# Feed-forward part of a cross-attention block: layer norm by per-tile statistics in halves, top-4 chain woven into the shared expert, six weight buffers instead of four

**Trace summary.** How to read it: one execution, slowest core, us unless ns; L and a number is a source line. 1 busy time by engine, 2 the same in 40 slices (tenths; PEclk the granted TensorE clock), 3 DMA queues, 4 the chain that set the end, 5 groups by cost and what they waited for, 6 DMA issues and landing times. The chain is left out here.

```text
span 1558.7 us, 65245 instructions
## 1 busy us (share of the span) xinstructions
PE 1394.4 (89%) x29992; PEld 943.8 (61%) x29999; DVE 863.1 (55%) x1287; ACT 714.2 (46%) x1046; POOL 498.8 (32%) x663
## 2 busy tenths in 40 slices
PE   2557999999999999999999999999999736999758
PEld 1412566677676767666677666776667634456317
DVE  5333767666667666666666676666663055114211
ACT  1222466656666656666666666566654211110103
POOL 0013344444444544444544444444431020000000
PEclk9776999999999999999999999999998566999958
DMA  4022333233332233332333332333210191000261
GB/s 100 0 40 60 67 92 68 63 73 73 72 92 63 63 77 70 78 86 63 68 77 67 90 72 63 73 74 73 71 43 3 57 256 28 0 0 5 68 156 48
DMA packets 250353, 104.86 MB, mean 67 GB/s; under 512 B 210208, under 2 KB 241760, under 8 KB 250080
## 3 DMA queue, kind: packets, MB, share of 16 engines
q1 hardware_dynamic: 250080, 100.68, 28.8%
HBM read 95.73 MB, written 4.91 MB: 65 GB/s over the span
## 5 line engine op out<-in xcount | busy, mean ns | idle before, releaser
L712 ACT ACTIVATE a_pt<-score 128x896 f32<-128x896 f32 x384 | 352.3, 918 | 259.4 <-PE score L612 134.4
L612 PE MATMUL score<-a_q_max,a_kT 32*128 32x112 f32 x6144 | 449.6, 285 | 1.6 <-ACT a_pt L712 0.8
L593 PE MATMUL wide<-a_kT,a_q_cur 32*112 32x512 f32 (+1 forms) x1536 | 420.4, 623 | 14.9 <-DVE a_kT L862 7.6
L873 DVE TENSOR_REDUCE a_m_part<-wide 112x2 f32<-112x1024 f32 x256 | 312.5, 1221 | 178.9 <-PE wide L593 174.6
L612 PEld LDWEIGHTS score<-a_q_max,a_kT 32*128 32x128 f32 x6144 | 380.5, 189 | 3.8 <-ACT a_pt L712 3.4
L785 POOL TENSOR_TENSOR a_sq<-kc 128x512 f32<-128x512 f32 x192 | 217.0, 1130 | 443.8 <-ACT kc L726 371.1
L667 PE MATMUL acc<-a_pt,a_v 128*32 128x56 f32 x12288 | 236.5, 218 | 0.8 <-issue 0.8
L593 PEld LDWEIGHTS wide<-a_kT,a_q_cur 32*112 32x112 f32 x1536 | 105.7, 171 | 188.4 <-issue 157.5
L556 PE MATMUL key<-a_yT,wk 128*32 128x512 f32 (+1 forms) x1536 | 202.9, 600 | 16.6 <-DVE a_yT L907 9.7
L875 DVE TENSOR_REDUCE a_m_part<-wide 112x2 f32<-112x920 f32 x128 | 142.6, 1114 | 123.3 <-PE wide L602 121.7
L667 PEld LDWEIGHTS acc<-a_pt,a_v 128*32 128x32 f32 x12288 | 178.0, 111 | 45.7 <-issue 3.5
(11 more groups left out here) (229 smaller groups left out, 1625.0 us busy)
## 6 DMA issues: line engine op xcount, KB each, us to landing
a_r_wide<-a_r_rows SPq DMA_DIRECT2D x256, 175.8 KB
y<-in_ctx_dram SPq DMA_DIRECT2D x128, 184.0 KB
w_up<-in_Wg_dram SPq DMA_DIRECT2D x16, 352.0 KB
w_up<-in_Wu_dram SPq DMA_DIRECT2D x16, 352.0 KB
w_down<-in_Wd_dram SPq DMA_DIRECT2D x16, 352.0 KB
a_r_rows<-a_r SPq DMA_DIRECT2D x96, 23.2 KB, 2.0
y<-in_ctx_dram SPq DMA_DIRECT2D x128, 1.5 KB
y<-in_ctx_dram SPq DMA_DIRECT2D x128, 2.0 KB
```

What stands on the lines that cost most here:

```text
L593: m = pe.matmul(ps[0:PR, j % 2, 0:w], q_cur[n.par][r, g, :], kT[n.par][g][r, c * BANK:c * BANK + w], start=True, stop=True)
L612: m = pe.matmul(score[:, j % 2, k * PR:(k + 1) * PR], kT[it.par][g][r, t * 128:(t + 1) * 128], q_max[g][r, 0, :], start=True, stop=(t < KT ...
L712: act.activation(pt[e % 2][:].rearrange("p j k q -> p j (k q)"), score[:, :, 0:4 * PR], ACT.Exp).then_inc(probs_done, 1)
L873: ins = dve.tensor_reduce(m_part[g][0:PR, pairs, c], ps[0:PR], AX.X, ALU.max)
```

**Starting point.**

- time, median of 3: 1554.95 us (1553.28 to 1556.49)
- the profiled execution: 1560.49 us, its span 1558.7 us
- TensorE busy, all: 1394.4 us (89%)
- VectorE busy, all: 863.1 us (55%)
- ScalarE busy, all: 714.2 us (46%)
- TensorE busy from 1255 to 1275 us: 0.49 of 20 us, granted clock 0.59
- the same, 1295 to 1315 us: 9.35 of 20 us, granted clock 0.54
- the same, 1335 to 1355 us: 20.00 of 20 us, granted clock 1.00
- the same, 1475 to 1495 us: 7.88 of 20 us, granted clock 0.55

**Task.**

```python
x = x + xattn(layernorm(x), ctx_1024, ...)      # 1792 tokens of 256
x = x + ffn(layernorm(x), ...)

def ffn(x):                                      # E, K, CAP = 32, 4, 32; F, FS = 176, 704
    probs = softmax(x @ Wr)
    topw, topi = top_k(probs, K)
    topw = topw / sum(topw)
    shared = silu(x @ Wsg) * (x @ Wsu) @ Wsd * sigmoid(x @ Wse)
    pos = (cumsum(one_hot(topi)) * one_hot(topi)).sum(-1) - 1      # place of a token in its expert
    xe[topi, pos] = x[token] where pos < CAP
    ye = (silu(xe @ Wg) * (xe @ Wu)) @ Wd                          # for each of 32 experts
    return shared + sum over the 4 of ye[topi, pos] * topw
```

**Change tried.** The layer norm's sum, centring, square and second sum over all tiles become `bn_stats` and `bn_aggr` for each tile, and one pass for each tile that subtracts the mean and multiplies. Bias add, residual add, statistics, turning and routing go in two parts, tiles 0 to 7 and 8 to 13. The split of h into bf16 parts moves to GpSimd. The shared expert's first up steps no longer wait for the counting: the instructions of the top-4 chain stand between `silu_up(0)` to `silu_up(7)` on VectorE, the counting matmuls behind up step 7, and ScalarE's two Exp in front of its third Silu. Two buffers for expert weights are added (one pair lies over `ctxT`, which is dead by then); group 4 is issued by SyncE and group 5 by ScalarE at the start of `routed_experts`.

```diff
@@ gpsimd, shared_expert
-            pool.tensor_tensor(x[:], x[:], bo[:].unsqueeze(1).broadcast_to([128, NT, D]), ALU.add).then_inc(bias_added, 1)
+            for n0, n1 in HALVES:          # ((0, 8), (8, NT))
+                pool.tensor_tensor(x[:, n0:n1], x[:, n0:n1], bo[:].unsqueeze(1).broadcast_to([128, n1 - n0, D]), ALU.add).then_inc(bias_added, 1)
             pool.wait_ge(h_ready, 2)
-            pool.tensor_tensor(sh.h_lo[:], h[:], sh.h_hi[:], ALU.subtract).then_inc(h_ready, 1)
+            pool.tensor_copy(sh.h_hi[:], h[:]).then_inc(h_split, 1)
+            pool.wait_ge(h_split, 1)
+            pool.tensor_tensor(sh.h_lo[:], h[:], sh.h_hi[:], ALU.subtract).then_inc(h_split, 1)
@@ tensor, shared_expert
-            pe.wait_ge(h_ready, 1)
-            for k in range(2 * NT):
...
+            for k, (n0, n1) in enumerate(HALVES):
+                pe.wait_ge(h_ready, k + 1)
+                for c in range(2):
+                    for n in range(n0, n1):
+                        at = (c * (n1 - n0) + n - n0) * 128
+                        m = pe.transpose((wide, rest)[k][:, at:at + 128], h[:, n, c * 128:(c + 1) * 128], ident[:])
+                m.then_inc(turned, 1)
...
+            for k, (n0, n1) in enumerate(HALVES):
+                pe.wait_ge(hT_ready, k + 1)
+                for n in range(n0, n1):
...
             def up(s):
+                if s == 1:
+                    pe.wait_ge(logits_ready, 1)
...
             for tg in range(len(GROUPS)):
                 for f in range(FC):
                     up(FC * tg + f)
-                if tg == 0:
-                    pe.wait_ge(place_ready, 1)
+                    if FC * tg + f == COUNT_AT:      # 7
+                        count()
                 if tg:
+                    if tg == 1:
+                        pe.wait_ge(place_ready, 1)
                     down(tg - 1)
@@ scalar, shared_expert
+                if s == 2:
+                    act.wait_ge(top_ready, 1)
+                    act.activation(wtop[:], wtop[:], ACT.Exp).then_inc(exp_done, 1)
+                    act.activation(sig[:], logits[:, :, E], ACT.Exp, scale=-1.0).then_inc(exp_done, 1)
@@ vector, shared_expert
-            chain(dve.tensor_reduce(mean_x[:], x[:], AX.X, ALU.add))
-            dve.scalar_tensor_tensor(out=h[:], ...).then_inc(centred, 1)
-            dve.wait_ge(squared, 1)
-            chain(dve.tensor_reduce(tmp[:], sq, AX.X, ALU.add))
...
+            for k, (n0, n1) in enumerate(HALVES):
+                dve.wait_ge(bias_added, k + 1)
+                dve.wait_ge(proj_done, k + 1)
+                chain(dve.tensor_tensor(x[:, n0:n1], x[:, n0:n1], (wide, rest)[k][...], ALU.add))
+                for n in range(n0, n1):
+                    last = dve.bn_stats(stats[:, n], x[:, n])
+                chain(last)
+                for n in range(n0, n1):
+                    last = dve.bn_aggr(moments[:, n], stats[:, n])
+                chain(last)
+                dve.tensor_scalar(var[:, n0:n1], moments[:, n0:n1, 1], EPS_LN, None, ALU.add).then_inc(var_done, 1)
+            for k, (n0, n1) in enumerate(HALVES):
...
+                for n in range(n0, n1):
+                    last = dve.tensor_scalar(h[:, n], x[:, n], moments[:, n, 0:1], rstd[:, n:n + 1], ALU.subtract, ALU.mult)
+                last.then_inc(h_ready, 1)
...
+            (maxima) silu_up(0) (indices) silu_up(1) (one-hot) silu_up(2) (sel) silu_up(3) (sel_b, weights' sum)
+            silu_up(4) (one-hot * weight) silu_up(5) (w_tok) silu_up(6) (w_hi, w_lo, sigmoid) silu_up(7) (place)
@@ routed_experts
+        sh.w_up += [sb("w_up4", [128, 2, 4, 2 * F]),
+                    env.ctxT[:].rearrange("p g t -> p (g t)")[:, 0:16 * F].rearrange("p (c e f) -> p c e f", c=2, e=4)]
+        sh.w_down += [sb(f"w_down{i}", [FH, 2, 4, D]) for i in (4, 5)]
...
-            for q in range(W_BUFS, QN):
-                sp.wait_ge(down_done, q - W_BUFS + 1)
+            sh.load(sp, a, 4)
+            for q in range(len(sh.w_up), QN):
+                sp.wait_ge(down_done, q - len(sh.w_up) + 1)
                 sh.load(sp, a, q)
@@ scalar, routed_experts
+            sh.load(act, a, 5)
             act.wait_ge(gathered, 1)
```

More of the change, by code:

```diff
@@ L1002, in __init__, with load @@
         self.loaded = loaded
-    def load(self, sp, a, q):
-        i, experts = q % W_BUFS, slice(4 * q, 4 * q + 4)
+    def load(self, queue, a, q):
+        i, experts = q % len(self.w_up), slice(4 * q, 4 * q + 4)
         for c in range(2):
             for k, name in enumerate(("Wg", "Wu")):
[L1009 to L1012, removed]
+                queue.dma_start(self.w_up[i][:, c, :, k * F:(k + 1) * F],
+                                a[name][experts, c * 128:(c + 1) * 128, :].rearrange("e k f -> k e f")).then_inc(self.loaded[i], 16)
+            queue.dma_start(self.w_down[i][:, c],
+                            a["Wd"][experts, c * FH:(c + 1) * FH, :].rearrange("e f n -> f e n")).then_inc(self.loaded[i], 16)
 W_BUFS = 4
@@ L1028, in shared_expert @@
         x, ident = env.x, env.ident
-        sq = env.ctxT[:].rearrange("p g t -> p (g t)")[:, 0:NT * D].rearrange("p (n d) -> p n d", d=D)
         h = sb("h", [128, NT, D])
@@ L1036, in shared_expert @@
         w_sdown = sb("w_sdown", [128, FC, D])
-        mean_x = sb("mean_x", [128, NT])
+        stats = sb("stats", [128, NT, 6])
+        moments = sb("moments", [128, NT, 2])
         var, lnv, rstd, tmp = (sb(n, [128, NT]) for n in ("var", "lnv", "rstd", "tmp"))
@@ L1064, in shared_expert @@
         bias_added = sem("bias_added")
-        x1_ready = sem("x1_ready")
-        centred = sem("centred")
-        squared = sem("squared")
         var_done = sem("var_done")
@@ L1071, in shared_expert @@
         h_ready = sem("h_ready")
+        h_split = sem("h_split")
         turned = sem("turned")
@@ L1089, in shared_expert @@
         STEPS = [(tg, f) for tg in range(len(GROUPS)) for f in range(FC)]
+        COUNT_AT = 7
+        HALVES = ((0, 8), (8, NT))
         def rows_of(f):
@@ L1134, in _ @@
                     m.then_inc(proj_done, 1)
-            pe.wait_ge(h_ready, 1)
-            for k in range(2 * NT):
[L1137 to L1142, removed]
-            pe.wait_ge(loaded, 7 * 16)
[L1144 to L1147, removed]
+            for k, (n0, n1) in enumerate(HALVES):
[5 more added lines that the diff above has]
+                m.then_inc(turned, 1)
+            pe.wait_ge(loaded, 7 * 16)
+            for k, (n0, n1) in enumerate(HALVES):
+                pe.wait_ge(hT_ready, k + 1)
+                for n in range(n0, n1):
+                    for c in range(2):
+                        m = pe.matmul(rest[:, 1536 + n * (E + 1):1536 + (n + 1) * (E + 1)], hT[:, c, n * 128:(n + 1) * 128],
+                                      w_route[:, c], start=(c == 0), stop=(c == 1))
             m.then_inc(routed, 1)
@@ L1173, in down, with count @@
                     m.then_inc(down_done, 1)
[L1176 to L1184, removed]
+            def count():
+                pe.wait_ge(sel_ready, 1)
+                for n in range(NT):
+                    o = wide[:, n * E:(n + 1) * E]
+                    for m_ in range(n):
+                        pe.matmul(o, ones_b[:], sel_b[:, m_], start=(m_ == 0), stop=False)
+                    m = pe.matmul(o, before_b[:], sel_b[:, n], start=(n == 0), stop=True)
+                m.then_inc(counted, 1)
             for tg in range(len(GROUPS)):
@@ L1196, in _ @@
             act.preload_act_table_set("natural_log_exp_and_others")
[L1197 to L1204, removed]
+            for k, (n0, n1) in enumerate(HALVES):
+                act.wait_ge(var_done, k + 1)
+                act.activation(lnv[:, n0:n1], var[:, n0:n1], ACT.Ln).then_inc(act_chain, 1)
+                act.wait_ge(act_chain, k + 1)
+                act.activation(rstd[:, n0:n1], lnv[:, n0:n1], ACT.Exp, scale=-0.5).then_inc(r0_done, 1)
+            for k, (n0, n1) in enumerate(HALVES):
                 act.wait_ge(turned, k + 1)
[L1206 to L1209, removed]
+                act.activation(hT[:, :, n0 * 128:n1 * 128], (wide, rest)[k][:, 0:(n1 - n0) * D].rearrange("p (c t) -> p c t", c=2),
+                               ACT.Copy).then_inc(hT_ready, 1)
             for s, (tg, f) in enumerate(STEPS):
@@ L1225, in chain @@
                 dve.wait_ge(chain_done, step[0])
-            dve.wait_ge(bias_added, 1)
-            for k, (src, n0, n1) in enumerate(((wide, 0, 8), (rest, 8, NT))):
+            for k, (n0, n1) in enumerate(HALVES):
+                dve.wait_ge(bias_added, k + 1)
                 dve.wait_ge(proj_done, k + 1)
-                ins = dve.tensor_tensor(x[:, n0:n1], x[:, n0:n1], src[:, 0:(n1 - n0) * D].rearrange("p (n d) -> p n d", d=D), ALU.add)
-                ins.then_inc(x1_ready, 1)
-            dve.wait_ge(x1_ready, 2)
@@ L1233, in _ @@
-            chain(dve.tensor_reduce(mean_x[:], x[:], AX.X, ALU.add))
```

(80 more changed lines are left out.)

**After the run.** The kernel now needs 3.0% less time.

The changed kernel takes 1509.55 us (median of 6, 1503.93 to 1514.04) against 1555.72 us (median of 6, 1551.69 to 1561.42): ratio 0.9699, 95% interval 0.9667 to 0.9731, or 46 us less. Its profiled execution took 1506.87 us, span 1505.0 us. VectorE (856.4 us) and ScalarE (713.9) are busy about as long as before, and TensorE 1374.8 us, 19.6 less.

What follows compares the result with a forecast made beforehand. One engine at a time before the shared expert, whose delayed start moves the end, then expert-weight refills with DMA 0.99 busy, were taken as bounds. 1555 - 22 (earlier start, net) - 19 (two refills) = 1514 us, range 1505 to 1525.

Steps and rivals of the forecast that it cites:

- Layer norm by tile and in halves: Between residual add and routing: per-tile statistics and one normalising pass ready h's halves near 1266 and 1269, instead of 1280.
- Routing still takes 10.7 us: Routing ahead of the shared expert: still about 10.7 us though overlapped by halves, ending near 1283.5.
- the shared expert starts 28 us sooner: Shared expert's start: when routing ends, near 1283.5 instead of 1311.93, 28 us.
- Counting and stalls inside the shared expert: Shared expert: counting moved inside, about 3 us; TensorE stalls beside the woven top-4 chain and lower-clock start, 3 us.
- the 3 us put to stalls and the cold start: Shared expert: 3 us for TensorE stalls while the top-4 chain is woven in, and for a start at lower clock.
- the case in which the end comes later: Shared expert: woven chain's waits keep TensorE at half clock, some 110 us of matmuls doubling, about 1620 us; slower 0.03.
- Two of four refills vanish: Expert weights: six buffers load groups 4 and 5 during gather, only 6 and 7 wait; 19 us saved.
- The sum, 41 us less, 1514 us: Whole kernel: 1555 - 22 - 19 = 1514 us, range 1505 to 1525, chance 0.96 of over 0.2% faster.

**Why the prediction was right, and which terms were mis-sized.**

The main cause of the 46 us: TensorE, which runs the shared expert with hardly a gap, starts it 32.0 us sooner (38.54 us after the first Wo matmul instead of 70.56), gives back 5.6 us later, and loses 18.5 us less to expert weights (from the end of the token gather to the last expert it is 43.11 us instead of 61.57). With one part undone at a time, the old layer norm costs 17.7 us, the chain ahead of the shared expert 9.3 and four buffers 21 us: 48 against the 46 or 47 (0.0301 of 1556) of the whole. In the profiles, from the first Wo matmul to the end, the same three losses are 16.0, 6.4 and 17.6 us, 40.0 of 45.8, so the parts add up to within some 6 us.

- *Layer norm by tile and in halves brings the first half of h to 24.6 us after the first Wo matmul, the second to 27.6.* Right: TensorE begins to turn the first half at 25.1 us (1258.58 - 1233.49), and VectorE ends the second at 27.6 (1259.03 + 2.03 - 1233.49). With the statistics alone and no halves turning began at 30.4 us, with the old norm at 38.8.
- *Routing still takes 10.7 us, so the shared expert starts 28 us sooner.* This term failed: routing took 8.00 us, and the start came 32.0 us sooner. In the changed kernel TensorE was granted 1.00 of its clock (2.4 GHz) from 1264 to 1268 us, the first half of routing, and 0.60 after; before it had 0.50 (1.2 GHz) over the second half of routing. In all four profiles with the halves routing took 7.87 to 8.97 us, in all three without them 9.33 to 11.41, so some of the gain goes with the halves. But the length of TensorE's wait ahead of turning doesn't set it: with the old norm, after 24.4 us, routing took 9.33 us; with statistics but no halves, after 16.1 us, it took 11.41. And the changed code itself gave 8.97 us in the profile with five buffers, where nothing ahead of routing differs. By the Trainium skill, "TensorE: Matmul & The Clock Gate", Part 1, the monitor that sets the clock runs freely, and the number of slow matmuls varies from run to run with where they fall in it; the 7.87 to 8.97 us of the same instructions agree. So about 1 of these 2.7 us is within what the same code varies by, and how the halves bring the rest stays open.
- *Counting and stalls inside the shared expert cost 6 us.* Near in size, with luck: 5.6 us were given back, but not as forecast. The shared expert is 4.1 us longer than before (120.90 against 116.81), 4.7 longer than with the chain put back ahead (116.16). Of this the counting matmuls are 2.6 us (3 forecast) and waits for VectorE only 0.2. Most of what remains is the start at a clock of 0.55 from 1272 to 1276 us: an estimate of 1.6 us, from 19.17 us for the first 40 up matmuls against 17.5 at the 0.44 us each with the chain put back ahead. So the 3 us put to stalls and the cold start were about 1.8. The other 1.5 us lie behind the shared expert, where the prediction had no term: the token gather takes 33.12 us instead of 31.61, its first matmuls at about the half clock. The chain of VectorE and ScalarE stayed ahead of TensorE, so the case in which the end comes later, the half clock through all of the shared expert, did not come: the granted clock was 1.00 from 1276 us on.
- *Two of four refills vanish, 19 us, and groups 6 and 7 still wait.* Right in size, 18.5 us, and on the last group; missed on group 6. Groups 4 and 5 load during the gather (DMA engines 0.87 busy from 1393 to 1413 us), group 6 was there in time, and only the last waited 4.7 us; its up matmuls began 31.5 us after the gather's end, where group 5's, whose place it was to take, began 33.0 us after it before. With five buffers it is 51.85 us from the gather's end to the last expert, with four 61.29: one refill each. The second issuing engine need not have helped: five buffers with no load from ScalarE lost no more than one refill, though the sixth buffer and that load were removed together. The Trainium skill, "Trainium Kernel Development and Optimization", Key Constraints, says that transfers issued from several engines share the same 16 DMA engines and save only issue time; these numbers agree.
- *The sum, 41 us less, 1514 us.* Measured 1509.55, inside the range of 1505 to 1525; from the first Wo matmul on the profiles give 45.8 us. Of the 4.8 us between, 3.6 are the earlier start of the up steps (42.1 us after the first Wo matmul predicted, 38.54 measured), of which routing's clock is the largest piece. The timed 46 us may also hold some of attention's clock, which the prediction left out: its last matmuls ran at 1.00 up to 1220 us in the changed kernel's profile and at 0.50 from 1200 us on in the one before.

**What to carry to other kernels.**

Find the engine that runs without a gap for longest and ask when it can start: work of other engines that stands ahead of it and isn't needed by its first steps can be put between those steps, if the pieces leave room on the average of the steps. Here VectorE has 3.4 us a step and uses 0.7; its two longest pieces took 3.27 us each, more than the slack of one step, and with two alternating PSUM halves TensorE waited 0.2 us in all. Where buffers are refilled at the pace of the memory and used faster, each buffer more can save one refill, until the last group no longer waits (here 9.4 us for the fifth buffer and 8.7 for the sixth). Undo parts one at a time and add up the losses, by stages as well as by time: here the times sum to 48 of 46 us and the stages to 40.0 of 45.8, and only the stages show that attention, which no part touched, moved too.

**What the runs showed of the hardware that was not expected.**

The gather stage took 33.11 or 33.12 us in all five profiles with the woven chain, and 31.61 in both with the chain ahead, though it has the same instructions and about the same wait (2.5 to 2.7 us) ahead of it. The difference is the granted clock (the figure before the DMA share) some 3 us into the stage. With four buffers, first with the woven chain, then with the chain ahead, as in the kernel before:

```profile
1402.70:1405.70 3.00, 3.00 (x24) 1.32 (x23) 3.00 (x3) 0.00 (x0) 0.00 (x0) 0.55 0.02 5
```

```profile
1431.70:1434.70 3.00, 3.00 (x44) 1.81 (x43) 3.00 (x3) 0.00 (x0) 0.00 (x0) 1.00 0.02 5
```

With six buffers, in the same order:

```profile
1395.90:1398.90 3.00, 3.00 (x25) 1.38 (x24) 3.00 (x3) 0.00 (x0) 0.00 (x0) 0.57 1.13 348
```

```profile
1411.50:1414.50 3.00, 3.00 (x44) 1.81 (x43) 3.00 (x3) 0.00 (x0) 0.00 (x0) 1.00 1.13 353
```

The transfers are not the reason: either clock comes with 5 GB/s and with about 350. Why the weave should decide how the clock meets this gap stays open; it was not tried further.

At the end of attention the same instructions met both clock levels as well. In six profiles the granted clock fell from 1.00 to 0.50 at about 1197 us and stayed there to the end of attention; in the changed kernel's it stayed at 1.00 up to 1220 us. From 1192 to 1196 us, just before the fall, TensorE was busy 3.2 to 3.6 us of the 4 in those six and 3.3 in the changed kernel's, so nothing in it tells the two apart. With the later fall the first Wo matmul started 7 to 8 us sooner. Why it differs stays open.
